# g's two parts a chunk apart, row sums from pair five on, and the first block's layer norm by row tiles, in a two-layer graph network

### What is the reference?

```
h = relu(layernorm(x))                       # x: 4096 x 256, adj: 4096 x 4096, float32
for W in (W1, W2):                           # layers one and two
    h = relu(concat([h, adj @ h], axis=1) @ W)
x = x + h
h = relu(layernorm(x))                       # last layer
head = (adj > 0) / max(sqrt(row count of adj > 0), 1e-12)
inc = adj + head
x = x + (inc @ h) / row sum of inc
```

### What was edited?

ScalarE writes the high part of layer one's g after chunk 6 instead of 7, and VectorE the low part after chunk 7 instead of 5. The sums of the late rows are spread over pairs 5 to 49 instead of 1 to 48; their loads start after the load of pair 7 instead of 4, and the places of the degree rows that need them move by one to three pairs. In the head, block 0 is loaded in four tiles, its layer norm is computed alone, and the normalised tiles are counted singly, so that each can be transposed when it is ready; block 1 gets statistics of its own.

```diff
-TAKE, MAKE, SPLIT_MADE_HI, SPLIT_MADE = 1, 3, 7, 5
+TAKE, MAKE, SPLIT_MADE_HI, SPLIT_MADE = 1, 3, 6, 7
-LN_HEAD = NB // 2
+X_LOADS = NB // 2
+LN_HEAD = 1 + X_LOADS
 def late_at(j):
-    return (49 * j) // PIECES
+    return 5 + (45 * j) // PIECES
 # SyncE
-            for b in range(2):
-                sp.dma_start(x_all[:, b, :, :], x_rows[b, :, :, :]).then_inc((x_first, x_loaded[0])[b], 16)
-            for i in range(1, LN_HEAD):
+            for t in range(IT):
+                sp.dma_start(x_all[:, 0, t, :], x_rows[0, :, t, :]).then_inc(x_first[t], 16)
+            sp.dma_start(x_all[:, 1, :, :], x_rows[1, :, :, :]).then_inc(x_loaded[0], 16)
+            for i in range(1, X_LOADS):
...
-                while late < PIECES and (late < LATE_RING or late_at(late - LATE_RING) + 6 <= i):
+                while late < PIECES and i >= (late_at(late - LATE_RING) + 5 if late >= LATE_RING else 7):
                     load_late_rows(late)
 # GpSimd
+                if b == 7:
+                    store_row(5, row_late, rd_mem, DEGREE_GROUPS[2])
                 if b:
                     fetch(b - 1)
+                if b == 4:
+                    store_row(4, row_late, rd_mem, DEGREE_GROUPS[1])
+                if b:
                     store_out(b - 1)
-                if b == 3:
-                    store_row(4, row_late, rd_mem, DEGREE_GROUPS[1])
-                if b == 6:
-                    store_row(5, row_late, rd_mem, DEGREE_GROUPS[2])
 # ScalarE
             def head_norm(b):
-                act.wait_ge(rstd_ready, b // 2 + 1)
+                act.wait_ge(rstd_ready, b // 2 + 2 if b else 1)
                 for t in range(IT):
                     n = b % 2 * IT + t
-                    ins = nc.scalar.activation(x_all[:, b, t, :], x_all[:, b, t, :], ACT.Relu,
-                                               bias=shift[:, n:n + 1], scale=rstd[:, n:n + 1])
-                ins.then_inc(normed, 1)
+                    nc.scalar.activation(x_all[:, b, t, :], x_all[:, b, t, :], ACT.Relu, bias=shift[:, n:n + 1],
+                                         scale=rstd[:, n:n + 1]).then_inc(normed, 1)
...
-            ln_root(1, 2 * IT)
+            ln_root(1, ONE)
             head_norm(0)
+            ln_root(2, OTHER)
             split_w(0)
...
-                while late < PIECES and late_at(late) <= i and i:
+                while late < PIECES and late_at(late) <= i:
                     sum_late(late)
-                if i == 3 * NP + 4:
+                if i == 3 * NP + 7:
                     take_row(4, row_late)
-                if i == 6 * NP + 4:
+                if i == 6 * NP + 7:
                     take_row(5, row_late)
 # VectorE
-            dve.wait_ge(x_first, 16)
-            head_sums(0)
+            for t in range(IT):
+                dve.wait_ge(x_first[t], 16)
+                last = ln_sums([x_all[:, 0, t, :]], t)
+            ln_stats(last, 1, ONE)
+            ln_rstd(1, ONE)
             dve.wait_ge(x_loaded[0], 16)
-            ln_stats(head_sums(1), 1, 2 * IT)
-            ln_rstd(1, 2 * IT)
+            ln_stats(head_sums(1), 2, OTHER)
+            ln_rstd(2, OTHER)
             split_w(0)
...
-                if (b, j) == (3, 2):
+                if (b, j) == (3, 3):
                     degrees(1)
-                if (b, j) == (6, 2):
+                if (b, j) == (6, 3):
                     degrees(2)
 # TensorE
             def head_turn(b):
-                pe.wait_ge(normed, b + 1)
                 if b:
                     pe.wait_ge(h_lo_ready, b)
                 for t in range(IT):
+                    pe.wait_ge(normed, IT * b + t + 1)
                     for k in range(K):
                         ins = nc.tensor.transpose(turned[:, k, t * P:(t + 1) * P],
...
-                if (b, j) == (3, 3):
+                if (b, j) == (3, 5):
                     pe.wait_ge(row_ready, 3)
-                if (b, j) == (6, 3):
+                if (b, j) == (6, 5):
                     pe.wait_ge(row_ready, 4)
```

More of the change, by code:

```diff
@@ L192, in gnn_kernel @@
         g_lo_ready = sem("g_lo_ready")
-        x_loaded = [sem(f"x_loaded{i}") for i in range(LN_HEAD)]
-        x_first = sem("x_first")
+        x_loaded = [sem(f"x_loaded{i}") for i in range(X_LOADS)]
+        x_first = [sem(f"x_first{t}") for t in range(IT)]
         normed = sem("normed")
@@ L232, in gnn_kernel @@
         w_raw += [nat[:, 2 * n:2 * n + 2, :] for n in range(2)]
+        ONE, OTHER, TWO = slice(0, IT), slice(IT, 2 * IT), slice(0, 2 * IT)
         def layer_of(q):
@@ L553, in split_w, with ln_root @@
                 nc.scalar.activation(w_of[W_ORDER[n][1]][HI], w_raw[n], ACT.Copy).then_inc(w_hi_ready, 1)
-            def ln_root(n, width):
+            def ln_root(n, part):
                 act.wait_ge(var_ready, n)
-                nc.scalar.activation(root[:, 0:width], var[:, 0:width], ACT.Sqrt).then_inc(root_ready, 1)
+                nc.scalar.activation(root[:, part], var[:, part], ACT.Sqrt).then_inc(root_ready, 1)
             def g_hi_from(source, dest, b):
@@ L623, in g_hi_of_x @@
             def g_hi_of_x(q):
-                act.wait_ge(normed, NB + IT * (q - NB))
+                act.wait_ge(normed, IT * q)
                 g_hi_from(nat[:, :, :], g_hi[0], q - NB - 1)
@@ L632, in after_graph_2 @@
                 if c == ROOT:
-                    ln_root(q - NB + LN_HEAD, IT)
+                    ln_root(q - NB + LN_HEAD, ONE)
                 if c in (NORM, NORM + 1):
@@ L696, in _ @@
                 if b % 2 == 0 and b + 2 < NB:
-                    ln_root(b // 2 + 2, 2 * IT)
+                    ln_root(b // 2 + 3, TWO)
                 if b < 2:
@@ L729, in _ @@
                 if i == LAST_ROOT:
-                    ln_root(NB + LN_HEAD, IT)
+                    ln_root(NB + LN_HEAD, ONE)
                 if i == LAST_NORM:
@@ L758, in ln_sums, with ln_stats @@
                 return ins
-            def ln_stats(last_sum, n, width):
+            def ln_stats(last_sum, n, part):
                 last_sum.then_inc(ln_step, 1)
                 dve.wait_ge(ln_step, 3 * n - 2)
-                for t in range(width):
+                for t in range(part.start, part.stop):
                     ins = nc.vector.bn_aggr(mv[:, t, :], stats[:, t, :])
@@ L767, in ln_stats, with ln_rstd @@
                 dve.wait_ge(ln_step, 3 * n - 1)
[L768 to L774, removed]
+                nc.vector.tensor_scalar(var[:, part], mv[:, part, 1], LN_EPS, None, ALU.add).then_inc(var_ready, 1)
+                nc.vector.tensor_scalar(nmean2[:, part], mv[:, part, 0], -2.0, None, ALU.mult).then_inc(ln_step, 1)
+            def ln_rstd(number, part):
                 dve.wait_ge(root_ready, number)
@@ L928, in after_graph_2 @@
                 if c == RSTD:
-                    ln_rstd(q - NB + LN_HEAD, IT)
+                    ln_rstd(q - NB + LN_HEAD, ONE)
                 if c == SPLIT_NORM:
@@ L1005, in _ @@
                     dve.wait_ge(x_loaded[b // 2 + 1], 16)
-                    dve.wait_ge(normed, b + 2)
+                    dve.wait_ge(normed, IT * (b + 2))
                     head_sums(b + 2)
-                    ln_stats(head_sums(b + 3), b // 2 + 2, 2 * IT)
+                    ln_stats(head_sums(b + 3), b // 2 + 3, TWO)
                 for c in chunks[1:]:
@@ L1011, in _ @@
                 if stats_now:
-                    ln_rstd(b // 2 + 2, 2 * IT)
+                    ln_rstd(b // 2 + 3, TWO)
                 if b < 2:
@@ L1060, in _ @@
                     dve.wait_ge(made_done, 3 * NB)
-                    ln_stats(ln_sums([made[:, t, :] for t in range(IT)]), LN_HEAD + 1, IT)
+                    ln_stats(ln_sums([made[:, t, :] for t in range(IT)]), LN_HEAD + 1, ONE)
                 if i == LAST_RSTD:
-                    ln_rstd(NB + LN_HEAD, IT)
+                    ln_rstd(NB + LN_HEAD, ONE)
                 if i == LAST_SPLIT:
```

### What did one profiled run look like?

One profiled execution on the slowest core, in us unless ns is written; L12 is line 12 of the kernel. 1 busy time (PEld: TensorE's weight loads), 2 busy tenths in 40 slices (PEclk: granted clock), 3 DMA queues, 4 the chain that ended last, 5 costly groups with the idle time before them and its releaser, 6 DMA issues.

```text
span 1205.1 us, 14873 instructions
## 1 busy us (share of the span) xinstructions
PE 1161.6 (96%) x5349; PEld 965.7 (80%) x5349; DVE 991.4 (82%) x917; ACT 626.1 (52%) x827; POOL 59.6 (5%) x112
## 2 busy tenths in 40 slices
PE   4999999999999999999999999999799999999997
PEld 3887878787787878888888888888678888888886
DVE  6977878668787777889888889887898888989886
ACT  5555555555565543345544544545666665655331
POOL 1000000000000000010000000000000000000000
PEclk9999999999999999999999999999999999999999
DMA  9778878888788967898999999999999999998631
GB/s 359 237 242 296 308 283 314 299 315 285 290 306 298 335 239 267 286 328 295 322 332 310 319 313 315 331 306 359 395 356 330 360 365 337 362 371 294 224 135 61
DMA packets 102120, 363.83 MB, mean 302 GB/s; under 512 B 11232, under 2 KB 11296, under 8 KB 102048
## 3 DMA queue, kind: packets, MB, share of 16 engines
q1 hardware_dynamic: 88400, 314.09, 72.7%
q0 software_dynamic: 13648, 48.80, 11.5%
HBM read 305.14 MB, written 57.70 MB: 301 GB/s over the span
## 4 chain that ended last, share of the span: by engine, by line
PE 88%; DVE 6%; ACT 2%; issue 2%; DMA 1%; SPq 0%; DVEq 0%; ACTq 0%
PE main L1088 28%; PE main L1090 28%; PE main L1089 28%; DVE lo L749 2%; DVE acc L816 1%; PE made L1090 1%; DMA rows_late<-adj_rows 1%; PE made L1088 1%; ACT hi L668 1%; PE made L1089 1%; DVE stats L757 1%; DVE lo_last L749 1%; ACT g_hi L560 1%; PE made L1158 1%; ACT x_all L566 0%
## 5 line engine op out<-in xcount | busy, mean ns | idle before, releaser
L1090 PE MATMUL main<-lo,g_hi 128*128 128x512 f32 x1280 | 498.9, 390 | 0.0
L1088 PE MATMUL main<-hi,g_hi 128*128 128x512 f32 x1200 | 470.3, 392 | 12.2 <-DVE lo L749 12.2
L1089 PE MATMUL main<-hi,g_lo 128*128 128x512 f32 x1200 | 467.1, 389 | 0.0
L668 ACT ACTIVATE hi<-raw 128x1024 fp32r<-128x1024 f32 x256 | 270.3, 1060 | 301.1 <-PE main L1090 249.0
L749 DVE TENSOR_TENSOR lo<-raw,hi 128x1024 fp32r<-128x1024 f32 x256 | 312.7, 1221 | 89.5 <-PE main L1090 86.7
L1090 PEld LDWEIGHTS main<-lo,g_hi 128*128 128x128 f32 x1280 | 240.6, 188 | 50.8
L1088 PEld LDWEIGHTS main<-hi,g_hi 128*128 128x128 f32 x1200 | 225.3, 188 | 62.4 <-ACT hi L668 14.5
L1089 PEld LDWEIGHTS main<-hi,g_lo 128*128 128x128 f32 x1200 | 225.4, 188 | 45.2
L816 DVE SCALAR_TENSOR_TENSOR acc<-raw,acc 128x1024 f32<-128x1024 f32 x120 | 146.0, 1217 | 0.7
L1088 PE MATMUL main<-hi_last,g_hi 128*128 128x512 f32 x336 | 132.1, 393 | 9.9 <-DVE lo_last L749 5.1
L1089 PE MATMUL main<-hi_last,g_lo 128*128 128x512 f32 x336 | 131.3, 391 | 0.0
(11 more groups left out here) (144 smaller groups left out, 1098.4 us busy)
## 6 DMA issues: line engine op xcount, KB each, us to landing
raw<-adj_t SPq DMA_DIRECT2D x280, 512.0 KB, 5.8
rows_late<-adj_rows SPq DMA_DIRECT2D x64, 512.0 KB, 8.0
inc_mem<-made SPq DMA_DIRECT2D x46, 512.0 KB, 6.6
h_old<-h_mem POOLq DMA_DIRECT2D x32, 512.0 KB, 6.6
nat<-adj_rows SPq DMA_DIRECT2D x32, 512.0 KB, 6.0
xblk<-adj_rows SPq DMA_DIRECT2D x32, 512.0 KB, 5.6
raw_first<-inc_mem SPq DMA_DIRECT2D x22, 512.0 KB, 5.8
raw_first<-adj_t SPq DMA_DIRECT2D x22, 512.0 KB, 5.8
```

The source lines that it names most:

```text
L668: nc.scalar.activation(hi_at(n), raw_at(n), ACT.Copy).then_inc(hi_ready, 1)
L1088: nc.tensor.matmul(dest, stationary[HI], moving[HI], start=start, stop=False)
L1089: nc.tensor.matmul(dest, stationary[LO], moving[HI], start=False, stop=False)
L1090: return nc.tensor.matmul(dest, stationary[HI], moving[LO], start=False, stop=stop)
```

### How fast was the old version?

| | before |
|---|---|
| median of 3 runs | 1209.71 us (1209.67 to 1210.03) |
| the profiled execution | 1206.91 us, its span 1205.1 us |
| TensorE busy | 1161.6 us (96%) |
| VectorE busy | 991.4 us (82%) |
| ScalarE busy | 626.1 us (52%) |
| chain that ended last | PE 88%, DVE 6%, ACT 2%, issue 2%, DMA 1% |
| granted TensorE clock, mean | 0.998 of full |
| DMA | 363.83 MB, mean 302 GB/s |

### What was predicted before the run?

TensorE is nearly never idle outside three short stretches, so time can only come from its waits there. Terms of -12, -3.4 and -4.7 us, less 1 for leaks, take 1209.7 to about 1190.5 us, range 1187 to 1198.

### What happened to the run time?

New time over old: 0.9839, so faster.

| | before | changed |
|---|---|---|
| median | 1209.69 us of 4 runs | 1189.56 us of 4 runs (1187.97 to 1191.3) |
| ratio | | 0.9839, 95% interval 0.9827 to 0.9852 |
| profiled execution, its span | 1206.91 us, 1205.1 us | 1187.97 us, 1186.2 us |

The spans of the two traces are 18.9 us apart. The page of the changed kernel: the engines' busy time, the chain by engine, and a group of 1200 products that read a high part of adj (hi), with TensorE's idle time before them in the last column. The last line is the same group on the page before.

What follows compares the result with a forecast made beforehand.

Steps and rivals of the forecast that it cites:

- 1 us for leaks: Whole kernel: 1 us taken off the summed gains of -12, -3.4 and -4.7 us for what leaks.
- first term: Layer one: TensorE's waits for lo, 12.2 us in 8 waits, go once g's parts are moved; about -12 us.
- no new wait would follow: Layer one: VectorE's four operations of 1.2 us fit between two TensorE chunks, which take 5.5 us.
- second term: Head: earlier statistics of four tiles and transposes overlapping by tile, against extra issues and a second root; net about -3.4 us.
- statistics of four tiles, as they land, end some 1.9 us sooner: Head: statistics of four tiles instead of eight (2.71 us), computed as tiles land, end some 1.9 us sooner.
- third term: Last layer: sums from pair five free ScalarE from waiting for late rows, so statistics start sooner; about -4.7 us.
- the statistics then wait for the transposes, at about 851.0: Last layer: statistics, before at 855.81 us, are then held only by the transposes, at about 851.0 us.
- rival of the forecast: Late rows, packed closer, land late; ScalarE holds 45 pairs up, 22 us, giving about 1212 us; slower given 0.04.

### Why was the prediction right, and where its terms were off?

The forecast was 1190.5 us, within 1187 to 1198; measured were 1189.56 us, against 1209.69 before. Its sum had three terms, -12, -3.4 and -4.7 us, and 1 us for leaks. The traces give -14.5, -1.7 and -2.7 us. The three places and their mechanisms were right, but each size was off, and that the total came within 1 us is luck: 2.5 us too little in the first term stand against 1.7 and 2.0 us too much in the others.

**The main cause: layer one.** Each engine works through its own sequence in order. Before the change VectorE came to the low part of g behind chunk 5, while ScalarE wrote the high part behind chunk 7. ScalarE could not start chunk 7 before TensorE had done with chunk 4, because the high parts of adj have a ring of three buffers. So VectorE stood up to 6.51 us in a block, with the low part of chunk 6, which TensorE needed, behind it in the sequence. In the first block before the change (timeline of ScalarE, VectorE and TensorE) this reads

```profile
114.46 1.06 ACT L668 ACTIVATE hi<-raw 128x1024 fp32r<-128x1024 f32 x1 [1.87 <-PE main L1090]
115.42 1.01 ACT L560 ACTIVATE g_hi<-made 128x1024 fp32r<-128x1024 f32 x1
...
118.83 1.22 DVE L749 TENSOR_TENSOR lo<-raw,hi 128x1024 fp32r<-128x1024 f32 x1
...
120.20 0.47 PE L1088 MATMUL main<-hi,g_hi 128*128 128x512 f32 x1 [1.76 <-DVE lo L749]
```

With only these two places put back, the kernel took 1202.6 us and the 12.2 us of waits returned to the tenth. With only the high part moved from 7 to 6 (low part at 5) it took 1190.17 us, with only the low part moved from 5 to 7 (high part at 7) 1189.79 us: either move breaks this chain of waits, so neither VectorE's load nor a late high part by itself was the cause, but the order of the two places. The Trainium skill (Trainium Architecture — The Big Picture, section Inside one NeuronCore) says that every engine has its own instruction stream and that engines synchronise only through semaphores; the traces agree: VectorE's 2.76 us of idleness that remain with the high part alone moved cost TensorE nothing, while its 6.51 us made TensorE wait 1.66 to 1.76 us in seven of the eight blocks and 0.53 us in the last.

**The first term was too small, 12 for 14.5.** The step that failed took the waits' sum as the whole price. In a stream TensorE's products overlap, and one ends 0.23 to 0.24 us after the other; the first product after a wait took 0.47 us from its start to its end. Before the change, in the chain that ended last, chunk 6 of the first block began so (start us, us, what):

```profile
118.92 1.15 DVE lo L749
120.20 0.47 PE main L1088
120.89 0.24 PE main L1090
```

That is 0.24 us more in each of the eight waits: 1.9 us on top of 12.2 is 14.1 of the 14.5 us. That no new wait would follow, since VectorE's four operations of 1.2 us fit into the time of two chunks, held: there is none.

**The second term was too large, 3.4 for 1.7.** The step "statistics of four tiles, as they land, end some 1.9 us sooner" failed. They ended at 7.06 us against 7.15 for eight tiles before, because the four transfers of 128 KB, issued from 0.74 to 2.5 us, let VectorE start at 2.91, 3.66, 5.59 and 6.63 us; the sum had put the four issues in place of one at nothing. The single transfer of 512 KB before had let it start at 4.44 us. With one transfer put back and all else of the change kept, scale and shift were ready at 7.70 instead of 8.99 us, and the first low part of the head started 1.46 us sooner. The Trainium skill (Trainium Kernel Development and Optimization, section Key Constraints) says that transfers from the different issuing engines share the same 16 DMA engines and interleave; the trace agrees in that, in its first 14 us, the queue of SyncE took 62.6% and that of GpSimd, with the weights, 23.8% of the 16 engines' time. The first weights landed 4.3 us after their issue beside the four transfers, and 6.1 us after it beside the single one, but no run took the weights away, so what made the tiles late is open. What the change gained in the head came mostly from the transposes, which ran beside the normalising and ended at 11.85 instead of 13.61 us; 0.43 us of these 1.76 us are the normalising's earlier start. No run put the whole head back, and the 1.7 us are from a trace that had the full clock there: in three other traces with the same head, where 0.83 of full was granted between 20 and 30 us, the head ended only 0.1 to 0.9 us sooner than before.

**The third term was too large, 4.7 for 2.7.** The mechanism was right: ScalarE stood before the late rows' sums, and with those put back the kernel took 1193.05 us, 3.5 us more. With the first loads alone put back the statistics started at 836.70 us, as with the change (836.69), so the sums' place did it. The step that failed is "the statistics then wait for the transposes, at about 851.0": in the kernel before, the transposes had run as follows (timeline of TensorE),

```profile
846.20 0.47 PE L1088 MATMUL main<-hi_last,g_hi 128*128 128x512 f32 x1 [1.72 <-DVE lo_last L749]
851.77 1.04 PE L1158 MATMUL made<-ident,xblk 128*128 128x128 f32 x8
```

ending at 852.8, not 851.0: pair 1 before them waits 1.72 us for its own low part, about as much as the forecast was out. That wait is untouched (1.78 us after the change), so the statistics, which started at 855.7 us, could come at most 2.9 us sooner, and did. A row of the timeline for the transposes would have given it.

The rival of the forecast, late rows landing too late when packed into 45 pairs, did not come: after the change no idle time of ScalarE stands before the group of sums, where 13.7 us stood before, 13.3 of them for the rows' transfers (a line of the page before and of the page after):

```profile
L661 ACT ACTIVATE rows_late<-rows_late 128x1024 f32<-128x1024 f32 x64 | 66.9, 1046 | 13.7 <-DMA rows_late<-adj_rows 13.3
L666 ACT ACTIVATE rows_late<-rows_late 128x1024 f32<-128x1024 f32 x64 | 66.7, 1043 | 0.0
```

### What carries over to other kernels?

Where two engines each process part of the same value at fixed places of their own sequences, write down for each place what it waits for. If engine B comes to its place long before engine A can finish its part, B stands still. That matters only if the bottleneck engine's next operand lies behind B's place; if it does, move either place. Price a removed wait as its length plus what the first instruction after it loses by not overlapping another (here 0.24 us), and cap the gain by the next input that arrives, read from its own row. A load split so that work may start sooner should be judged by the landing of its last piece.

### What did the runs show of the hardware?

TensorE's granted clock (the share of the full clock that the chip allows it) fell in the middle of a busy kernel, and not to the same extent in every execution of one kernel. With only the low part moved, TensorE waited 2.58 us before pair 1 of the last layer (timeline), and then the view by windows has

```profile
830.97 0.77 PE L1094 MATMUL main<-hi_last,g_hi 128*128 128x512 f32 x1 [2.58 <-DVE lo_last L755]
```

```profile
831.00:838.00 7.00, 7.00 (x24) 5.59 (x25) 4.22 (x2) 1.92 (x1) 0.00 (x0) 0.78 1.03 420
```

a mix of the levels 1.2 and 2.4 GHz, where the changed kernel's trace, behind a wait of 1.78 us, has

```profile
830.00:838.00 8.00, 7.91 (x39) 6.69 (x40) 5.65 (x6) 1.92 (x1) 0.00 (x0) 1.00 1.02 410
```

The length of the wait does not settle it: in the changed kernel a wait of 2.06 us was followed by 0.79 of full from 849 to 857 us, and with only the first loads of the late rows put back one of 2.07 us at the same place was followed by 1.00. From the last transposes of layer two to VectorE's first operation after the last product the trace with only the low part moved took 401.0 us (783.98 to 1185.02) against 397.1 us (783.91 to 1180.99). Of the 3.9 us, 2.3 were there when the statistics started (55.1 against 52.8 us after the transposes), 0.8 of them from the longer wait; later stretches differ too (0.83 of full from 1165 to 1175 us, where the changed kernel has 1.00), and no run separates the rest. The four runs of the changed kernel fall apart in a like way: 1188.0 and 1188.1 us at a mean clock of 0.998 and 1.000, 1191.1 and 1191.3 us at 0.995, which is as much as the change to the late rows brought. The place of a fall probably counts, though no run tests it: a slower pair 1 delays the transposes, and with them the statistics and VectorE's chain behind them.
